# Another order of the same steps, and other engines for some copies, in a four-layer graph network

### What does this kernel compute?

```python
# x: 16 graphs x 512 nodes x 256 features; adj: 16 x 512 x 512; 8 heads of 32
h = relu(layernorm(x)); x = x + gat1(h, adj)      # layer 0: one head
    # hidden = h @ w; e = leaky(s1_i + s2_j); softmax over edges; elu(attn @ hidden)
h = relu(layernorm(x)); x = x + attention(h, adj) # layer 1: 8 heads
    # softmax(where(adj, q @ k.T / sqrt(32), -inf)) @ v, then relu(.) @ Wo
h = relu(layernorm(x)); x = x + gat8(h, adj)      # layer 2: 8 heads
    # e = leaky(s_i + s_j, 0.2); softmax over edges; elu(alpha @ h)
h = relu(layernorm(x))                            # layer 3: 8 heads
c = attention(h, adj)
x = x + gate * h + (1 - gate) * c                 # gate = sigmoid([c, h] @ Wg.T + bg)
```

### What does the change do?

The table has the same steps in another order. MOVERS names the other engine for 53 of 136 copies (the letter `d`, VectorE, stands for 45 tiles after, 48 before), EDGES exchanges the engines of two edge tiles of v = 5 and DELAY has other numbers, and now also a list for GpSimd. Shown are the start of the table, the stretch with the third layer's first chain, and the lists.

```diff
 TABLE = """
-ht:0.0 stats:0 norm:0 ht:0.1 w0:0 v0:0.0 v0:0.1 mask:0 v0:0.2 v0:0.3 stats:1 s2:0 ht:1.0 norm:1 e:0.0 ht:1.1 v0:1.0
-v0:1.1 mask:1 v0:1.2 e:0.1 v0:1.3 e:0.2 tr:0.0 tr:0.1 e:0.3 s2:1 pv0:0.0 tr:0.2 e:1.0 pv0:0.1 e:1.1 tr:0.3 elu:0.0
+w0:0 ht:0.0 stats:0 ht:0.1 norm:0 v0:0.0 mask:0 v0:0.1 stats:1 v0:0.2 v0:0.3 s2:0 norm:1 e:0.0 ht:1.0 mask:1 e:0.1
+ht:1.1 v0:1.0 v0:1.1 e:0.2 tr:0.0 v0:1.2 v0:1.3 tr:0.1 s2:1 e:0.3 pv0:0.0 tr:0.2 e:1.0 pv0:0.1 tr:0.3 e:1.1 pv0:0.2
...
-tr:3.9 xp:4 tr:3.10 xa:4.0 xa:4.1 tr:3.11 xa:4.2 xa:4.3 tr:3.12 vp:3.1 xb:4.0 xb:4.1 sc:3.15 xb:4.2 sc:3.16 pv:3.0
-tr:3.13 xb:4.3 bc:4.0 tr:3.14 bc:4.1 bc:4.2 tr:3.15 tr:3.16 ms:4.0 ms:4.1 ms:4.2 sc:3.17 ms:4.3 sc:3.18 pc:4.0
-sc:3.19 bc:4.3 tr:3.17 pc:4.1 bc:4.4 tr:3.18 sc:3.20 pc:4.2 bc:4.5 pc:4.3 sc:3.21 pc:4.4 sc:3.22 bc:4.6 bc:4.7
-pv:3.1 maskt:1.0 ri:3.0 pc:4.5 pc:4.6 sc:3.23 pc:4.7 sc:3.24 sc:3.25 rb:3.0 no:3.0 tr:3.19 sc:3.26 tr:3.20 tr:3.21
-z2:4 tr:3.22 elu:4.0 elu:4.1 sc:3.27 elu2:4.0 sc:3.28 tr:3.23 elu2:4.1 tr:3.24 sc:3.29 pv:3.2 sc:3.30 tr:3.25
-tr:3.26 stats:6 tr:3.27 sc:3.31 norm:6 tr:3.28 tr:3.29 tr:3.30 ri:3.1 ht:6.0 ht:6.1 tr:3.31 pv:3.3 rb:3.1 qk:6.0.0
+tr:3.8 tr:3.9 tr:3.10 xa:4.0 xa:4.1 xa:4.2 xa:4.3 tr:3.11 vp:3.1 xb:4.0 xb:4.1 sc:3.15 tr:3.12 pv:3.0 xb:4.2 sc:3.16
+sc:3.17 tr:3.13 xb:4.3 tr:3.14 bc:4.0 tr:3.15 bc:4.1 bc:4.2 tr:3.16 ms:4.0 ms:4.1 tr:3.17 sc:3.18 ms:4.2 sc:3.19
+ri:3.0 ms:4.3 pc:4.0 bc:4.3 pc:4.1 bc:4.4 tr:3.18 sc:3.20 pc:4.2 bc:4.5 pc:4.3 sc:3.21 bc:4.6 pc:4.4 bc:4.7 pc:4.5
+sc:3.22 rb:3.0 tr:3.19 sc:3.23 pc:4.6 sc:3.24 pc:4.7 sc:3.25 sc:3.26 tr:3.20 tr:3.21 sc:3.27 tr:3.22 tr:3.23 z2:4
+pv:3.1 sc:3.28 elu:4.0 tr:3.24 elu:4.1 no:3.0 sc:3.29 elu2:4.0 elu2:4.1 tr:3.25 stats:6 sc:3.30 tr:3.26 tr:3.27
+sc:3.31 tr:3.28 pv:3.2 norm:6 tr:3.29 ri:3.1 tr:3.30 ht:6.0 ht:6.1 tr:3.31 rb:3.1 pv:3.3 qk:6.0.0 qk:6.0.1 no:3.1
...
 MOVERS = {
     0: "aaaa",
-    1: "aadd",
-    2: "aaddaadaadadadddaadaaaddaddaaada",
-    3: "daaaadadaaadddddaadaaaaaaaadaada",
-    6: "adaadddadadaadaadaaaaaaadaaaaada",
-    7: "aaaddaaadadaddaaaadaaaaaadddaada",
+    1: "dadd",
+    2: "daadadaddadddaaaadadaadadaadadaa",
+    3: "aaaaaaddaaadaadadadadaaaaaaaaada",
+    6: "adaadaaaaaadaaaaadaaaaaadddadada",
+    7: "daadaaaadaaaadadadddaadaaaadaada",
 }
 
-EDGES = {4: "daddaada", 5: "ddddaada"}
+EDGES = {4: "daddaada", 5: "ddaddada"}
 
 DELAY = {
-    "act": {"sc": 4, "e": 2, "v0": 1, "rb": 1, "pc": 1, "ms": 4, "xa": 4, "vp": 2, "qk": 2, "gate": 1, "pv0": 1,
-            "stats": -1, "z2": 1, "y": -3, "ri": -2, "ad": -2, "ga": -1, "w0": 1, "cn": -2, "wa": -1, "maskt": 2},
-    "dve": {"mask": 5, "xp": 4, "elu2": 1, "bc": 3, "y": 1, "maskt": 4, "qk": 3, "xa": 7, "gate": 5, "cn": 6,
-            "no": 2, "v0": -1, "w0": -2, "pv0": 1, "rb": -1, "ms": -2, "cols": 2, "norm": -1, "wa": -2, "ad": -1,
-            "bias": 2, "z2": -1},
-    "pe": {"pv": 4, "mask": 2, "ad": 1, "ri": -1, "z2": -3, "ht": 1, "wa": -2, "e": 1, "cols": -1, "elu2": -3,
-            "cn": 1, "vp": 1, "no": 1, "w0": 1},
+    "pe": {"ad": 6, "bc": -1, "bias": 1, "cn": 2, "cols": 4, "e": 4, "elu": 5, "elu2": 6, "ga": 1, "gate": 3,
+            "ht": -1, "mask": -3, "maskt": 1, "ms": 1, "no": 1, "norm": 3, "pv": 4, "pv0": 1, "qk": 1, "rb": -1,
+            "ri": 3, "rows": 2, "stats": 3, "v0": 1, "vp": 1, "w0": -3, "wa": 2, "xa": -3, "xb": 1, "xp": 13, "y":
+            1, "z2": 5},
+    "act": {"ad": 3, "bc": -1, "bias": 7, "cn": 15, "cols": 3, "e": 3, "elu": -2, "elu2": 13, "ga": 8, "gate": 8,
+            "ht": -2, "mask": 9, "maskt": -1, "ms": -3, "no": 9, "norm": 8, "pc": -1, "pv": -1, "pv0": -1, "qk":
+            1, "rb": 3, "ri": 8, "rows": 6, "s2": 1, "sc": 4, "v0": -1, "vp": 1, "w0": 7, "wa": -3, "xa": 4, "xp":
+            15, "y": 15, "z2": -2},
+    "dve": {"ad": -3, "bc": 3, "bias": 15, "cn": 6, "cols": 1, "e": -1, "elu": -3, "elu2": -3, "gate": 11, "ht":
+            2, "mask": 5, "maskt": 3, "ms": 2, "no": 2, "norm": -1, "pc": 13, "pv": -3, "pv0": -3, "qk": 3, "rb":
+            -2, "ri": -1, "rows": 2, "s2": 11, "stats": 1, "tr": 1, "v0": 2, "vp": -3, "w0": 7, "wa": -2, "xa": 6,
+            "xb": 15, "xp": 2, "y": 1, "z2": -3},
+    "pool": {"ad": 8, "bc": 5, "bias": 9, "cn": 15, "cols": 5, "e": -2, "elu": 7, "elu2": 4, "ga": 10, "gate": 5,
+            "ht": 12, "mask": -2, "maskt": 13, "ms": -3, "no": 3, "norm": 4, "pc": 3, "pv": 11, "qk": -1, "rb": 4,
+            "ri": 2, "rows": -2, "s2": 6, "sc": 15, "stats": 4, "tr": 5, "v0": 3, "w0": 7, "wa": -3, "xa": 11,
+            "xb": 6, "xp": 4, "y": 1},
 }
```

More of the change, by code:

```diff
@@ L64 @@
 TABLE = """
-ht:0.0 stats:0 norm:0 ht:0.1 w0:0 v0:0.0 v0:0.1 mask:0 v0:0.2 v0:0.3 stats:1 s2:0 ht:1.0 norm:1 e:0.0 ht:1.1 v0:1.0
-v0:1.1 mask:1 v0:1.2 e:0.1 v0:1.3 e:0.2 tr:0.0 tr:0.1 e:0.3 s2:1 pv0:0.0 tr:0.2 e:1.0 pv0:0.1 e:1.1 tr:0.3 elu:0.0
-pv0:0.2 pv0:0.3 tr:1.0 e:1.2 elu:0.1 elu2:0.0 tr:1.1 elu2:0.1 pv0:1.0 stats:2 tr:1.2 pv0:1.1 pv0:1.2 ht:2.0 ht:2.1
-ad:0 maskt:0.0 norm:2 qk:2.0.0 e:1.3 elu:1.0 qk:2.0.1 elu2:1.0 vp:2.0 tr:1.3 pv0:1.3 wa:0 elu:1.1 sc:2.0 elu2:1.1
-vp:2.1 sc:2.1 tr:2.0 stats:3 qk:2.1.0 sc:2.2 sc:2.3 sc:2.4 sc:2.5 tr:2.1 sc:2.6 tr:2.2 qk:2.1.1 tr:2.3 sc:2.7 tr:2.4
@@ L70 @@
[L70 to L74, removed]
@@ L75 @@
-sc:3.4 tr:3.0 sc:3.5 sc:3.6 y:2.0 y:2.1 stats:4 qk:3.1.0 sc:3.7 tr:3.1 tr:3.2 qk:3.1.1 norm:4 tr:3.3 tr:3.4 sc:3.8
-sc:3.9 ht:4.0 ht:4.1 sc:3.10 sc:3.11 tr:3.5 rows:4 tr:3.6 vp:4.0 tr:3.7 tr:3.8 sc:3.12 cols:4 sc:3.13 vp:4.1 sc:3.14
-tr:3.9 xp:4 tr:3.10 xa:4.0 xa:4.1 tr:3.11 xa:4.2 xa:4.3 tr:3.12 vp:3.1 xb:4.0 xb:4.1 sc:3.15 xb:4.2 sc:3.16 pv:3.0
-tr:3.13 xb:4.3 bc:4.0 tr:3.14 bc:4.1 bc:4.2 tr:3.15 tr:3.16 ms:4.0 ms:4.1 ms:4.2 sc:3.17 ms:4.3 sc:3.18 pc:4.0
-sc:3.19 bc:4.3 tr:3.17 pc:4.1 bc:4.4 tr:3.18 sc:3.20 pc:4.2 bc:4.5 pc:4.3 sc:3.21 pc:4.4 sc:3.22 bc:4.6 bc:4.7
@@ L80 @@
-pv:3.1 maskt:1.0 ri:3.0 pc:4.5 pc:4.6 sc:3.23 pc:4.7 sc:3.24 sc:3.25 rb:3.0 no:3.0 tr:3.19 sc:3.26 tr:3.20 tr:3.21
-z2:4 tr:3.22 elu:4.0 elu:4.1 sc:3.27 elu2:4.0 sc:3.28 tr:3.23 elu2:4.1 tr:3.24 sc:3.29 pv:3.2 sc:3.30 tr:3.25
-tr:3.26 stats:6 tr:3.27 sc:3.31 norm:6 tr:3.28 tr:3.29 tr:3.30 ri:3.1 ht:6.0 ht:6.1 tr:3.31 pv:3.3 rb:3.1 qk:6.0.0
-qk:6.0.1 no:3.1 y:3.0 y:3.1 vp:6.0 stats:5 sc:6.0 sc:6.1 vp:6.1 norm:5 sc:6.2 tr:6.0 sc:6.3 sc:6.4 ht:5.0 ht:5.1
-sc:6.5 tr:6.1 sc:6.6 tr:6.2 sc:6.7 rows:5 tr:6.3 tr:6.4 vp:5.0 tr:6.5 sc:6.8 cols:5 sc:6.9 sc:6.10 vp:5.1 tr:6.6
@@ L85 @@
[L85 to L94, removed]
@@ L95 @@
-sc:7.24 tr:7.18 gate:6.1 sc:7.25 sc:7.26 pv:7.1 tr:7.19 tr:7.20 rb:7.0 tr:7.21 no:7.0 tr:7.22 sc:7.27 sc:7.28
-tr:7.23 tr:7.24 sc:7.29 tr:7.25 tr:7.26 sc:7.30 sc:7.31 pv:7.2 cn:7.0 tr:7.27 tr:7.28 ri:7.1 tr:7.29 tr:7.30 pv:7.3
-rb:7.1 tr:7.31 ga:7.0 ga:7.1 no:7.1 cn:7.1 gate:7.0 gate:7.1
+w0:0 ht:0.0 stats:0 ht:0.1 norm:0 v0:0.0 mask:0 v0:0.1 stats:1 v0:0.2 v0:0.3 s2:0 norm:1 e:0.0 ht:1.0 mask:1 e:0.1
+ht:1.1 v0:1.0 v0:1.1 e:0.2 tr:0.0 v0:1.2 v0:1.3 tr:0.1 s2:1 e:0.3 pv0:0.0 tr:0.2 e:1.0 pv0:0.1 tr:0.3 e:1.1 pv0:0.2
@@ new lines @@
+elu:0.0 e:1.2 pv0:0.3 tr:1.0 elu:0.1 elu2:0.0 tr:1.1 elu2:0.1 stats:2 pv0:1.0 tr:1.2 pv0:1.1 pv0:1.2 norm:2 e:1.3
+ht:2.0 ht:2.1 qk:2.0.0 qk:2.0.1 elu:1.0 tr:1.3 pv0:1.3 elu2:1.0 maskt:0.0 vp:2.0 ad:0 elu:1.1 elu2:1.1 sc:2.0
+stats:3 wa:0 vp:2.1 sc:2.1 tr:2.0 sc:2.2 norm:3 qk:2.1.0 sc:2.3 sc:2.4 tr:2.1 sc:2.5 qk:2.1.1 sc:2.6 tr:2.2 tr:2.3
+sc:2.7 tr:2.4 sc:2.8 ht:3.0 tr:2.5 sc:2.9 tr:2.6 sc:2.10 ht:3.1 tr:2.7 sc:2.11 pv:2.0 sc:2.12 sc:2.13 tr:2.8 sc:2.14
+sc:2.15 tr:2.9 tr:2.10 sc:2.16 sc:2.17 tr:2.11 sc:2.18 qk:3.0.0 tr:2.12 sc:2.19 sc:2.20 tr:2.13 tr:2.14 sc:2.21
@@ new lines @@
+sc:2.22 tr:2.15 ri:2.0 tr:2.16 qk:3.0.1 tr:2.17 sc:2.23 bias:0 sc:2.24 tr:2.18 rb:2.0 tr:2.19 pv:2.1 sc:2.25 sc:2.26
+tr:2.20 no:2.0 tr:2.21 tr:2.22 sc:2.27 tr:2.23 tr:2.24 sc:2.28 sc:2.29 tr:2.25 sc:2.30 tr:2.26 sc:2.31 pv:2.2
+tr:2.27 sc:3.0 ri:2.1 tr:2.28 tr:2.29 sc:3.1 sc:3.2 tr:2.30 tr:2.31 pv:2.3 rb:2.1 sc:3.3 sc:3.4 no:2.1 maskt:0.1
+sc:3.5 tr:3.0 sc:3.6 y:2.0 y:2.1 qk:3.1.0 stats:4 sc:3.7 tr:3.1 norm:4 tr:3.2 qk:3.1.1 tr:3.3 tr:3.4 sc:3.8 sc:3.9
+ht:4.0 ht:4.1 sc:3.10 tr:3.5 rows:4 sc:3.11 vp:4.0 tr:3.6 cols:4 tr:3.7 sc:3.12 sc:3.13 vp:4.1 xp:4 sc:3.14 vp:3.0
@@ new lines @@
+sc:3.31 tr:3.28 pv:3.2 norm:6 tr:3.29 ri:3.1 tr:3.30 ht:6.0 ht:6.1 tr:3.31 rb:3.1 pv:3.3 qk:6.0.0 qk:6.0.1 no:3.1
+y:3.0 y:3.1 stats:5 sc:6.0 sc:6.1 vp:6.0 sc:6.2 norm:5 vp:6.1 tr:6.0 sc:6.3 sc:6.4 sc:6.5 tr:6.1 ht:5.0 ht:5.1
+sc:6.6 tr:6.2 sc:6.7 rows:5 vp:5.0 sc:6.8 tr:6.3 tr:6.4 cols:5 sc:6.9 sc:6.10 vp:5.1 sc:6.11 tr:6.5 xp:5 tr:6.6
+qk:6.1.0 xa:5.0 xa:5.1 xa:5.2 tr:6.7 maskt:1.0 sc:6.12 tr:6.8 xa:5.3 xb:5.0 xb:5.1 pv:6.0 xb:5.2 tr:6.9 xb:5.3
+tr:6.10 maskt:1.1 sc:6.13 sc:6.14 qk:6.1.1 bc:5.0 tr:6.11 bc:5.1 tr:6.12 ms:5.0 bc:5.2 ms:5.1 ms:5.2 ms:5.3 bc:5.3
@@ new lines @@
+pc:5.0 pc:5.1 bc:5.4 pc:5.2 bc:5.5 pc:5.3 sc:6.15 bc:5.6 pc:5.4 bc:5.7 pc:5.5 sc:6.16 pc:5.6 sc:6.17 ri:6.0 sc:6.18
+tr:6.13 sc:6.19 pc:5.7 sc:6.20 tr:6.14 sc:6.21 tr:6.15 sc:6.22 pv:6.1 tr:6.16 z2:5 elu:5.0 rb:6.0 tr:6.17 elu:5.1
```

(9 more changed lines are left out.)

### What did one profiled run look like?

The page is one execution under the profiler, slowest core; times in us unless marked ns, Lnnn a source line. Parts: engine busy times, 40 slices in busy tenths (PEclk is TensorE's granted clock), DMA queues, the critical chain, the costliest instruction groups (busy, mean ns, idle before and its releaser), DMA issues. The chain is left out here.

```text
span 335.0 us, 7451 instructions; the slowest of 8 cores (333.3 to 335.0 us)
## 1 busy us (share of the span) xinstructions
PE 296.8 (89%) x2652; PEld 223.2 (67%) x2652; DVE 256.5 (77%) x621; ACT 223.5 (67%) x527; POOL 76.9 (23%) x128
## 2 busy tenths in 40 slices
PE   0789977899999997999877899999977899999993
PEld 0658745666687676789645667579854576687773
DVE  2459884598898898998795498998959748887734
ACT  1147724499897688869685078765875949978821
POOL 2110311250000105537831010634864000000000
PEclk9999999799999999999999999999997999999998
DMA  6990003526350073000000430044000071800101
GB/s 135 287 298 2 2 1 64 125 45 146 66 124 3 1 166 87 0 3 4 4 2 0 108 81 0 3 95 97 2 2 0 0 164 36 182 2 31 34 2 63
DMA packets 14954, 20.68 MB, mean 62 GB/s; under 512 B 2371, under 2 KB 7750, under 8 KB 14918
## 3 DMA queue, kind: packets, MB, share of 16 engines
q1 hardware_dynamic: 14918, 20.20, 25.3%
HBM read 6.56 MB, written 1.05 MB: 23 GB/s over the span
## 5 line engine op out<-in xcount | busy, mean ns | idle before, releaser
L797 DVE CUSTOM_DVE_ANT_0 probs<-pscore,mask 128x512 f32<-128x512 f32 x128 | 84.2, 685 | 21.6 <-issue 18.5
L668 ACT ACTIVATE probs<-probs,shift 128x512 f32<-128x512 f32 x128 | 91.6, 718 | 12.2 <-DVE shift L797 12.0
L1039 PE MATMUL ptrans<-ident,probs 128*128 128x128 f32 x544 | 79.1, 276 | 7.7 <-ACT probs_t L677 4.7
L1039 PEld LDWEIGHTS ptrans<-ident,probs 128*128 128x128 f32 x544 | 62.6, 141 | 27.6 <-issue 11.9
L1032 PE MATMUL pscore<-stack 96*128 96x512 f32 x128 | 57.0, 485 | 5.1 <-DVE shift L797 2.9
L677 ACT ACTIVATE probs_t<-ptrans 128x512 f32<-128x512 f32 x82 | 47.4, 592 | 8.8 <-PE ptrans L1039 8.1
L1065 PE MATMUL pout<-probs_t,val 128*32 128x256 f32 x512 | 32.0, 392 | 1.3 <-ACT val L602 1.3
L402 DVE COPY probs_t<-ptrans 128x512 f32<-128x512 f32 x46 | 31.0, 684 | 2.7 <-PE ptrans L1039 2.6
L1032 PEld LDWEIGHTS pscore<-stack 96*128 96x128 f32 x128 | 22.8, 191 | 12.5 <-DVE shift L797 4.8
L1135 PE MATMUL ptrans<-part,edges 128*128 128x66 bf16 x768 | 25.7, 193 | 0.1
L1135 PEld LDWEIGHTS ptrans<-part,edges 128*128 128x128 bf16 x768 | 24.4, 97 | 1.9 <-issue 1.5
(11 more groups left out here) (136 smaller groups left out, 491.9 us busy)
## 6 DMA issues: line engine op xcount, KB each, us to landing
stack<-split SPq DMA_DIRECT2D x96, 128.0 KB, 2.4
probs_t<-in_adj SPq DMA_DIRECT2D x2, 1024.0 KB, 9.8
x<-in_x SPq DMA_DIRECT2D x8, 128.0 KB, 4.9
result<-hn SPq DMA_DIRECT2D x4, 256.0 KB, 2.2
w_v<-in_wv SPq DMA_DIRECT2D x2, 256.0 KB, 7.6
w_qk<-in_wg SPq DMA_DIRECT2D x1, 512.0 KB, 4.0
ot<-in_w0t SPq DMA_DIRECT2D x1, 256.0 KB, 3.1
w_s<-in_w SPq DMA_DIRECT2D x1, 256.0 KB, 5.6
```

The costliest lines, as they stand in the source:

```text
L668: sc.activation(buf[:, :], buf[:, :], ACT.Exp, scale=-1.0, bias=shift[g][:, step[2]:step[2] + 1], accum_out=sums[g][:, b, t, head:head + 1 ...
L797: vec.tensor_tensor_reduce(out=probs[turn(step, SCORES) % RING][:, :], in0=pscore[turn(step, SCORE_BANKS) % 3][:, :], in1=mask[g][:, t, :] ...
L1039: last = nc.tensor.transpose(dst[:, P * c:P * c + P], src[:, P * c:P * c + P], ident[:, :])
```

### How fast was the old version?

| | |
|---|---|
| median of 3 runs | 337.83 us (337.01 to 339.35) |
| the profiled execution's own time | 336.75 us |
| span of its slowest core | 335.0 us (cores: 333.3 to 335.0) |
| TensorE matmul busy | 296.8 us (89% of the span) |
| VectorE busy | 256.5 us (77%) |
| ScalarE busy | 223.5 us (67%) |
| GpSimd busy | 76.9 us (23%) |
| mean granted TensorE clock, core 6 | 0.986 |

### What was predicted before the run?

TensorE was taken to bound the kernel, busy 296.8 of 335.0 us; 337.8 less 1.5 (front), 1 (normalized rows) and 1.5 (copies and scores) gave 333.8 us, 8 times in 10 between 327 and 339.5.

### What happened to the run time?

Change in run time: -0.42%.

| | before | changed |
|---|---|---|
| median of 20 runs | 338.19 us (337.01 to 339.75) | 336.81 us (335.23 to 358.9) |
| ratio, 95% interval | | 0.9958 (0.9944 to 0.9972) |
| span of the slowest core in the profiled execution | 335.0 us | 335.0 us |
| spans of the eight cores there | 333.3 to 335.0 us | 329.2 to 335.0 us |
| TensorE matmul busy, slowest core | 296.8 us | 298.9 us |

The changed kernel is 0.42% faster, about 1.4 us.

The account below looks back on a forecast made before the run.

Parts of the forecast that it names:

- faster by over 1%: Whole kernel: the outcome case of a gain above 1%, given chance 0.54, against 0.31 within 1% and 0.15 slower.
- Sum: 337.8 - 1.5 - 1 - 1.5: Whole kernel: start time less gains at the front, in normalized-row waits and in copy and score waits, giving 333.8 us.
- The product of the score columns: Kernel start: first layer's score-column product goes ahead of the first transpose; 2.2 us leave the front, 1.5 counted.
- The waits for normalized rows behind the start: Third layer's chains and fourth layer's first graph: evener attention steps and more cover win 1 of 2.5 us.
- The waits for copies and scores: Middle of the kernel: TensorE's waits for transpose-bank copies and VectorE's score pass, 9.2 us, 1.5 counted as gained.
- some 4: Kernel end: us of TensorE idle time in the tail behind the last product, its order and length kept.
- Only which bank is late: Transpose-bank copies: 53 change engines, net three go from VectorE to ScalarE, so load hardly changes.
- The rival named in the forecast: Two chains: ScalarE's early mask-sum copies block its queue; 3 us per chain plus 1 elsewhere, about 341 us.

### Why was the prediction right and wrong?

The forecast was 333.8 us, 1.2% less than the 337.8 it started from; the change measured 0.42% less (336.81 against 338.19 us, ratio 0.9958, 0.9944 to 0.9972), inside the range of 327 to 339.5 but with a third of the gain. It called "faster by over 1%" the likeliest case, and that missed.

**Main cause of the measured outcome.** The new order does shorten the program, by about 4 us on its best cores, but the time is that of the slowest of eight cores, and the new order makes slow cores common: TensorE's granted clock falls to half on them, near 171 us for nearly 7 us, where in the kernel before it had been 3.4 us. Cores at a mean granted clock of 0.989 to 0.994 ("undisturbed" below) took 329.7 us on average after the change and 333.8 before. The mean over all cores fell by 2.6 us, from 334.3 to 331.7; the mean of the slowest fell from 335.8 to 334.9 (measured in different sessions, between which the kernel before itself differed by 0.8; the time, within one session, fell by 1.4). Before, 2% of the cores had a mean clock of 0.983 or less; after, 40%, and the 20% below 0.98 took 334.7 us. In 15 of 18 executions at least one of the eight cores was in that last group.

**What showed it.** With otherwise idle transposes put into TensorE's waits near 161 to 174 and 246 to 254 us of the changed kernel, the half clock disappeared there on every core of the profiled execution, no core in five executions stayed at 0.983 or less, the gap from the mean core to the slowest went from 3.3 to 1.5 us, and the ratio to the kernel before from 0.9958 (0.9944 to 0.9972) to 0.9932 (0.9900 to 0.9964). Core 4, which had lost most, took 80.8 us in place of 82.7 over the first layer 2 chain (the third layer's chain of dependent steps, of which a core runs one for each of its two graphs), close to the undisturbed ones (80.5 to 80.8). With a third place near 40 us filled too the ratio was 0.9910 (0.9885 to 0.9934), clear of the changed kernel's; the forecast for the change had been 0.988. The mean core stayed at 331.7 and 331.5 us, since the idle work costs something too, mostly in the last 80 us. The same means in the kernel before cost 0.43%, so it is no gain in itself. With its cost counted in, filling the waits brought back some 0.5 of the missing 0.8%. What else is seen in the traces lies in the terms below, in a later start of single cores (1.65 us on the slowest of the profiled execution) and in new waits of 0.7 to 1.8 us for the transfers that stack the score operands of the last layer. These last two were not changed alone, so their share isn't shown.

**The step that failed.** "Sum: 337.8 - 1.5 - 1 - 1.5" took waits off the slowest core of one execution and left the clock and the other cores out. It had no term for what the waits that remain do to the clock, and none for the maximum over cores. The total of 4 us is what undisturbed cores gained (4.1), but partly by luck: one term was right, one too small, one gave nothing, and gains that the forecast had no term for made up for it. Its three terms, one by one:

- The product of the score columns, moved into the idle start, was to be worth 1.5 us. Moved alone in the old order it gave a ratio of 0.9956, which is 1.5 us (the medians, 335.52 against 337.37, are 1.85 apart). This term was right, and it alone is as large as the whole measured change. Taken back out of the new order, it cost undisturbed cores 1.2 us.
- The waits for normalized rows behind the start were to give 1 us. On undisturbed cores they fell from 2.5 to 0.8 us, so 1.7. The direction was right.
- The waits for copies and scores were to give 1.5 of 9.2 us. They didn't fall: those for the score pass went from 2.9 us to none, those for copies rose from 6.3 us to between 8.7 and 10.4. The undisturbed cores gained in other places instead, 1.5 us up to the start of layer 2 and 2.1 us in the second layer 2 chain; which waits gave these wasn't separated.

The tail kept its length, as forecast: from the last product's end to the end of the span 5.1 us before and 5.2 to 5.3 after. The "some 4" given for it was too short, which doesn't enter the sum.

"Only which bank is late" made little of the copies' engines. With the order of the changed kernel, but every copy on the engine that made it before, the kernel took 345.81 us, 2.6% more than before, with 19.8 us of waits for copies. The net count of three tiles said nothing of this; what counts is where each copy stands in its engine's queue. The Trainium skill, TensorE: Matmul & The Clock Gate, Part 1, calls the queues of ScalarE and VectorE strictly first in, first out. The trace agrees: a tile that TensorE had transposed by about 245.0 us was copied at 246.96, behind the operations that end layer 2 on VectorE, and TensorE waited 2.60 us for its bank.

**The rival named in the forecast** was ScalarE waiting early for the mask sums, 341 us. It isn't in the traces: the stretch that holds the first of the two chains (from the first graph's layer 2 to the second graph's) took 80.9 us before and 80.5 on an undisturbed core after, and the one with the second 63.8 and 61.7.

**What stays open.** Why, with the same four waits (1.03, 0.80, 0.56 and 1.23 us, equal within 0.02 us on all eight cores), the clock fell on cores 3, 4 and 5 near 171 us and not on the other five; core 0 and core 3 came out of the last of these waits at 172.12 and 172.14 us, and only core 3 fell. Whether the parts of the change add up in the time: the new order with the first product late measured 0.9970 (0.9946 to 0.9993). The engine of the one copy that made the wait of 2.60 us wasn't changed alone, nor were the new copy engines tried in the old order.

### What carries over to other kernels?

When a program runs on all cores and the slowest one is timed, list spans and granted clocks of all cores and compare the mean, the undisturbed cores and the slowest, each by itself; here an order that won 4 us on its best cores won 2.6 on the mean core and 1.4 in the time. Look in a schedule for stretches where several waits of TensorE fall together ahead of dense work, as at the end of a dependent chain: on three of eight cores such a stretch cost 2 us on top of its waits. Work moved into idle time at the start, in front of a normalization that is waited for, was here the part that gave what was forecast, and a copy's engine has to be chosen together with the order.

### What was not expected of the hardware?

- TensorE's granted clock fell to half after waits of at most 1.23 us each (1.03, 0.80, 0.56 and 1.23 us between 165 and 174 us on core 4), with short work between them, and stayed there for nearly 7 us, most of it full work. It did so on three of eight cores, though all eight had these four waits, equal within 0.02 us.
- A mean clock lower by some 0.015 went with 5 us more: cores at 0.989 to 0.994 took 329.7 us and those below 0.98 took 334.7. Not all of it is the clock; on the slowest core of the profiled execution 1.65 us were there at the start.
- Idle transposes in the waits raised the mean clock of the kernel before from 0.987 to 0.995 and made it 0.43% slower.
